# Attention scores on the 32 array rows of each head, three heads at a time, without the zero-padded query buffer

## Chip, cores and metric

The kernel runs on the 8 cores of one Trainium2 chip. Each core handles 8 of the 64 images, and no core waits for another. The metric is device microseconds of the slowest core, as a median of several runs.

## What is computed

A small vision tower over 64 images of 224 x 224 (196 tokens of width 192 each): patch embedding, a test-time-training attention, a mixture of 4 experts, causal attention with sinks and rotary positions, and a soft mixture of 64 experts. The change touches the causal attention alone (12 heads of 16 channels):

```python
q = _apply_rope(q, cos, sin)
k = _apply_rope(k, cos, sin)
scale = 1.0 / jnp.sqrt(jnp.float32(hd))
att = jnp.einsum('bhqd,bhkd->bhqk', q, k) * scale
causal = jnp.tril(jnp.ones((T, T), dtype=bool))
att = jnp.where(causal[None, None], att, -jnp.inf)
sink_col = jnp.broadcast_to(sinks.reshape(1, H, 1, 1), (B, H, T, 1))
att = jnp.concatenate([sink_col, att], axis=-1)
att = jax.nn.softmax(att, axis=-1)[..., 1:]
y = jnp.einsum('bhqk,bhkd->bhqd', att, v)
```

## The kernel before

One program with three long stages on each core. The first (patches, test-time training, 4 experts) works through the images in a software pipeline. The second, in the function `attention_dispatch_stage`, does the causal attention of image m together with the slot dispatch of image n = m - 1 (logits, weights, slot sums) and the front of image f = m + 1 (layer norm, q, k and v). The third runs the 64 soft experts. The order of the work is written out by hand for each engine, in the function `body` of `tensor`, `scalar`, `vector` and `gpsimd`; every engine goes through its list in order, and semaphores join them.

The 196 tokens are two tiles t of 98 (TP). The 12 heads are four groups g of three (GH); a head takes 32 of the 96 partitions of a group (SLOT), 16 with channels and 16 with zeros. For one image:

- `turn_qk` (PE, L1301) transposes q and k of all heads into PSUM banks 0 to 3, one bank a group. `qkT_out` (ACT, L1513, groups 0 and 1) and `qkT_half` (DVE, L1685, groups 2 and 3) copy them to SBUF: k to `kT` in one copy, q to `qT` in three, one for each head of the groups. `qT` has a copy of the group's 96 partitions for each head, in which only that head's 32 are ever written; the rest was zeroed once by POOL (`clear`, L1171). So a score matmul contracts 96 rows, of which 64 meet zeros.
- `scores` (PE, L1314) gives head j of a group bank j. It waits until the bank is free (`pT_done`, the copy of the transposed weights of the same head of the group before), multiplies for both token tiles (98 columns of keys for t = 0, 196 for t = 1, L1325; an fp32 matmul shows as two records), adds the causal mask twice (bf16, L1328), and signals the head.
- `peaks` (DVE, L1674 on) takes two maxima for each head and signals `npk_done`; `weights_exp` (ACT, L1533) takes the exponentials; `turn_scores` (PE, L1337) transposes the three blocks of a head; `weightsT_out` (ACT, L1542) copies them, after all exponentials of the group; `values` (PE, L1349 and L1350) multiplies by v, with the three heads of a group on 32 output partitions each.

PE's order in a loop iteration, around these: logits 0, turn_qk, logits 1, turn_weights 0, logits 2, scores 0, slot_sums 0, turn_scores 0, turn_weights 1, scores 1, logits 3, turn_scores 1, values 0, scores 2, slot_sums 1, turn_scores 2, values 1, turn_weights 2, scores 3, slot_sums 2, turn_scores 3, values 2 and 3, and then the transposes and projections of the end. DVE's order: column peaks 0, slot norm 3 of the image before, qkT_half, column peaks 1, peaks 0, column peaks 2, slot_stats 0 (L1740), peaks 1, slot norm 0, layer norm of f, column peaks 3, peaks 2, normalise, slot_stats 1, slot norm 1, peaks 3, then slot_stats 2, slot norm 2, the attention output and the end. For image 0, `turn_qk` and `scores` of group 0 are issued inside the last steps of the stage before (L592 on), and there is no slot work beside it; image 7 has no image f beside it.

Of the kernel before, what the change touches and what calls it, by code (L numbers as in the profile page):

```python
# [20 lines left out]
TOKENS = GRID * GRID  # L21
TT = 2
TP = TOKENS // TT
# [3 lines left out]
HEADS, HD = 12, 16  # L27
# [20 lines left out]
class Stage:  # L48
# [4 lines left out]
    def sb(self, name, shape, dt=F32):  # L53
        return self.ctx.enter_context(self.nc.sbuf_tensor(f"{self.name}_{name}", shape, dt, side=self.side))

    def sem(self, name):
        return self.nc.alloc_semaphore(f"{self.name}_{name}")
# [922 lines left out]
GH = 3  # L980
GROUPS = HEADS // GH
SLOT = 32
CAUSAL = TOKENS + TP
# [7 lines left out]
def attention_dispatch_stage(nc, ctx, a, H, ident, ps):  # L991
# [9 lines left out]
    sb, sem = st.sb, st.sem  # L1001
# [50 lines left out]
    rstd = sb("rstd", [TP, TT])  # L1052
    rot_c = sb("rot_c", [TP, TT, 2 * D])
    qk = sb("qk", [TP, TT, 2 * HEADS, SLOT])
    kT = sb("kT", [GH * SLOT, GROUPS, TOKENS])
    qT = sb("qT", [GH * SLOT, GROUPS, GH, TOKENS])
    v1 = sb("v1", [TP, TT, HEADS, SLOT])
    y_raw = sb("y_raw", [GH * SLOT, GROUPS, TOKENS])
    peak = sb("peak", [TP, TT, HEADS])
# [50 lines left out]
    qkT_done = sem("qkT_done")  # L1110
# [3 lines left out]
    pT_done = sem("pT_done")  # L1114
# [50 lines left out]
    def clear():  # L1165

        nc.gpsimd.memset(shift_w[:], 0.0)
        nc.gpsimd.memset(v1[:, :, :, HD + 1:], 0.0)
        nc.gpsimd.memset(v1[:, :, :, HD:HD + 1], 1.0)
        nc.gpsimd.memset(qk[:], 0.0)  # L1170
        nc.gpsimd.memset(qT[:], 0.0)  # L1171
        nc.gpsimd.memset(d_xn[0][:], 1.0)
        nc.gpsimd.memset(d_xn[1][:], 1.0)
        nc.gpsimd.memset(ones[:], 1.0)
        nc.gpsimd.memset(w_in[:], 0.0).then_inc(cleared, 1)
# [94 lines left out]
    def tensor(pe):  # L1270
# [44 lines left out]
        def scores(n, g):  # L1315

            if g == 0:
                pe.wait_ge(qkT_done, n * 2 + 2)
            for j in range(GH):
                h = g * GH + j  # L1320
                if h >= GH:
                    pe.wait_ge(pT_done, n * HEADS + (h - GH + 1))

                for t, o in ((0, ps[0:TP, j, 0:TP]), (1, ps[0:TP, j, TP:CAUSAL])):
                    nc.tensor.matmul(o, qT[:, g, j, t * TP:(t + 1) * TP], kT[:, g, 0:(t + 1) * TP],  # L1325
                                     start=t == 0, stop=True, skip_group_check=True)
                for m in (ps[0:TP, j, 0:TP], ps[0:TP, j, TOKENS:CAUSAL]):
                    mm = nc.tensor.matmul(m, ident_b[0:TP, 0:TP], mask_qk[:], start=False, stop=True, skip_group_check=True)  # L1328
                mm.then_inc(scores_psum, 1)
# [109 lines left out]
        def body(m, n, f, rest=False):  # L1439
# [7 lines left out]
            if not rest: scores(m, 0)  # L1447
            if B: slot_sums(n, 0)
            turn_scores(m, 0)
            if B: turn_weights(n, 1)  # L1450
            scores(m, 1)
            if B: logits(n, 3)
            turn_scores(m, 1)
            values(m, 0)
            scores(m, 2)
            if B: slot_sums(n, 1)
            turn_scores(m, 2)
# [41 lines left out]
    def scalar(act, mix_weights):  # L1499
# [13 lines left out]
        def qkT_out(n):  # L1513

            act.wait_ge(qkT_psum, n + 1)
            nc.scalar.copy(kT[:, 0:2], ps[0:GH * SLOT, 0:2, TOKENS:2 * TOKENS])
            for j in range(GH):
                rows = slice(SLOT * j, SLOT * (j + 1))
                ins = nc.scalar.copy(qT[rows, 0:2, j], ps[rows, 0:2, 0:TOKENS])
            ins.then_inc(qkT_done, 1)  # L1520

        def sink_exp(n):

# [66 lines left out]
        def body(m, n, f, rest=False):  # L1590

            B, C = n is not None, f is not None
            if B: d_xnT_out(n)
            if not rest: v_out(m)
            if B: d_exp(n, 0)
            if not rest: qkT_out(m)
            if B: d_weights_out(n, 0)
            if B: d_exp(n, 1)
            weights_exp(m, 0)
            weightsT_out(m, 0)  # L1600
            if B: d_weights_out(n, 1)
            if B: d_exp(n, 2)
            weights_exp(m, 1)
            weightsT_out(m, 1)
            weights_exp(m, 2)
            weightsT_out(m, 2)
            if B: d_weights_out(n, 2)
            if B: d_exp(n, 3)
            weights_exp(m, 3)
            y_raw_out(m, 0)  # L1610
            weightsT_out(m, 3)
            sink_exp(m)
            y_raw_out(m, 1)
            if B: d_weights_out(n, 3)
            if C: xnT_out(f)
            yT_out(m)
            if B: mix_exp(n)

        def tail(n):
# [8 lines left out]
            mix_exp(n)  # L1628

        return AttentionScalar(body, tail, xnT_out, v_out, qkT_out)  # L1630

    def vector(dve, mix_weights):
# [52 lines left out]
        def qkT_half(n):  # L1685

            dve.wait_ge(qkT_psum, n + 1)
            nc.vector.tensor_copy(kT[:, 2:4], ps[0:GH * SLOT, 2:4, TOKENS:2 * TOKENS])
            for j in range(GH):
                rows = slice(SLOT * j, SLOT * (j + 1))  # L1690
                ins = nc.vector.tensor_copy(qT[rows, 2:4, j], ps[rows, 2:4, 0:TOKENS])
            ins.then_inc(qkT_done, 1)

        every_t = sinks.unsqueeze(1).to_broadcast([TP, TT, HEADS])

# [103 lines left out]
        def body(m, n, f, rest=False):  # L1799
# [8 lines left out]
            if not rest: qkT_half(m)  # L1808
# [29 lines left out]
        def tail(n):  # L1838
# [4 lines left out]
            for q in range(1, QUARTERS):  # L1843
# [12 lines left out]
            assert own.n == DIS_STEPS  # L1856

        return AttentionVector(body, tail, fold_shift, lambda n: layernorm(n, Steps(dve, front_steps, n * FRONT_STEPS)), normalise, rotate, qkT_half,
                               peaks)

    return Attention(load=load, clear=clear, clear_rows=clear_rows, prepare=prepare, prepare_squares=prepare_squares, prepare_roots=prepare_roots,
                     sync=sync, gpsimd=gpsimd, tensor=tensor, scalar=scalar, vector=vector)

# [353 lines left out]
def build(nc, a, out):  # L2217

    slots_dram = nc.dram_tensor("slots", (128, IMAGES, ST * D), F32, kind="Internal").ap()
    outs_dram = nc.dram_tensor("slot_outs", (128, IMAGES, ST * D), F32, kind="Internal").ap()  # L2220
    with (
        nc.sbuf_tensor("h", [TP, IMAGES, TT * D], F32) as H,
        nc.sbuf_tensor("ident", [128, 128], F32) as ident,
    ):
        with ExitStack() as late:
            with ExitStack() as ctx:
                ps = ctx.enter_context(nc.psum_tensor("token_psum", [128, 8, 512], F32))
                attention = attention_dispatch_stage(nc, ctx, a, H, ident, ps)
                mix_weights, weights = token_stages(nc, a, H, ident, ps, attention, slots_dram, late)
            experts_combine_stage(nc, a, H, ident, mix_weights, slots_dram, outs_dram, weights, out)  # L2230
# [117 lines left out]
```

## Time and profile before

| | |
|---|---|
| median of 3 runs | 868.62 us (863.62 to 870.25) |
| span of the profiled execution, core 3, the slowest | 865.2 us (cores 852.7 to 865.2) |
| busy: PE, DVE, ACT, POOL | 723.5, 469.5, 320.5, 140.2 us |
| attention stage on core 3, from the first transposes of q and k to the end of image 7 | from 309 to about 636 us |
| score matmuls (L1325) and masks (L1328) | 384 and 192 records, 313 to 597 us |

Busy times of PE are those of pipelined matmuls, whose ends are modelled: a record of 196 fp32 columns shows 328 ns, while records follow each other every 165 ns or so. What one costs is therefore read from the starts of successive lines. Spans of an engine's waiting are read from the gap ahead of an instruction.

### The profile page before, as it was taken

What the parts mean: (1) busy time and instruction counts of PE and PEld (TensorE: products, weight loads), DVE (VectorE), ACT (ScalarE), POOL (GpSimd) and SP (SyncE); (2) the same over time, 40 slices, a digit from 0 to 9 for tenths busy, and PEclk for the clock granted to TensorE, in tenths of its full rate; (3) what the DMA queues carried; (4) which work ended last, traced back from release to release, by engine and by line L of the source; (5) the groups of instructions that cost most, each with busy time, mean ns of one, the idle gap of its engine ahead of it and who ended that gap; (6) DMA issues with size and microseconds to landing.
All of it is one profiled execution on the core that took longest, in us unless ns stands there. A gap on an engine that the chain in (4) does not pass through costs nothing.

```text
span 865.2 us, 13440 instructions; the slowest of 8 cores (852.7 to 865.2 us)
## 1 busy us (share of the span) xinstructions
PE 723.5 (84%) x5176; PEld 652.3 (75%) x5176; DVE 469.5 (54%) x1578; ACT 320.5 (37%) x788; POOL 140.2 (16%) x119
## 2 busy tenths in 40 slices
PE   1022659999999898999999999998849999998998
PEld 0010448788887886879888887987839999898998
DVE  2022334766666663889889898987651222222343
ACT  0001113343343144557585664856423333333000
POOL 2001454344555300001010011000100000000000
PEclk7555678999999998999999999999869999999999
DMA  1020100000000007000000000000066999999671
GB/s 38 27 69 33 45 21 10 11 10 10 1 1 1 1 4 226 1 2 38 37 3 37 2 37 2 37 37 2 37 182 193 289 299 312 289 300 260 163 205 36
DMA packets 36568, 71.59 MB, mean 83 GB/s; under 512 B 2288, under 2 KB 31638, under 8 KB 32631
## 3 DMA queue, kind: packets, MB, share of 16 engines
q1 hardware_dynamic: 27417, 64.04, 25.1%
q10 hardware_dynamic: 9088, 6.69, 2.7%
q8 instruction: 41, 0.67, 0.3%
q14 instruction: 22, 0.18, 0.1%
HBM read 56.54 MB, written 13.79 MB: 81 GB/s over the span
## 4 chain that ended last, share of the span: by engine, by line
PE 56%; DVE 19%; DMA 9%; SPq 7%; POOL 3%; issue 2%; ACT 1%; another core or an unknown queue 1%; DVEq 0%; POOLq 0%; ACTq 0%
PE exp_psum L2055 8%; PE exp_psum L2067 5%; SPq L281 5%; PE token_psum L1392 5%; PE exp_psum L2091 5%; PE token_psum L1325 4%; PE token_psum L427 4%; DMA expw_x<-slots 4%; PE token_psum L526 3%; PE token_psum L512 3%; PE token_psum L1434 3%; DMA exp_x<-slots 3%; DMA ad_mhalf<-in_mhalf 2%; PE token_psum L85 2%; DVE ad_slot_in L1756 2%
## 5 line engine op out<-in xcount | busy, mean ns | idle before, releaser
L2164 DVE COPY exp_y<-exp_psum 128x384 f32<-128x384 f32 x32 | 16.3, 552 | 122.6 <-PE exp_psum L2067 122.6
L1533 ACT ACTIVATE ad_weights<-token_psum,ad_npk 98x98 f32<-98x98 f32 x192 | 59.8, 393 | 16.3 <-DVE ad_npk L1682 16.2
L1325 PE MATMUL token_psum<-ad_kT,ad_qT 96*98 96x196 f32 (+1 forms) x384 | 63.1, 299 | 0.0
L2055 PE MATMUL exp_psum<-exp_xT,expw_w 97*128 97x128 f32 (+1 forms) x528 | 62.2, 278 | 0.0
L2055 PEld LDWEIGHTS exp_psum<-exp_xT,expw_w 97*128 97x128 f32 (+1 forms) x528 | 61.5, 195 | 0.0
L427 PE MATMUL token_psum<-tm_w_in,tm_xnT 96*98 96x384 f32 (+3 forms) x128 | 39.8, 461 | 23.7 <-ACT tm_xnT L620 23.7
L1392 PE MATMUL token_psum<-ad_d_xnT,ad_phi 96*128 96x196 f32 x256 | 51.1, 346 | 0.6 <-ACT ad_d_xnT L1558 0.6
L1239 POOL TENSOR_TENSOR ad_s_rstd<-ad_s_veps,ad_mhalf 128x2 f32<-128x2 f32 x32 | 22.3, 695 | 179.1 <-DVE ad_s_veps L1748 179.1
L1434 PE MATMUL token_psum<-ad_d_xn,ad_d_weights 98*128 98x193 f32 x256 | 50.6, 336 | 0.0
L2119 ACT ACTIVATE exp_xT<-exp_psum,expw_shift,expw_gain 96x128 f32<-96x128 f32 x64 | 23.9, 449 | 71.6 <-PE exp_psum L2040 71.6
L526 PE MATMUL token_psum<-tm_moe,tm_hidT 97*98 97x192 f32 (+1 forms) x256 | 47.4, 327 | 3.4 <-DVE tm_acc L861 2.1
L427 PEld LDWEIGHTS token_psum<-tm_w_in,tm_xnT 96*98 96x98 f32 (+1 forms) x128 | 23.0, 186 | 35.7 <-issue 35.1
L512 PE MATMUL token_psum<-tm_m_xnT,tm_moe 97*96 97x196 f32 (+1 forms) x256 | 49.7, 343 | 0.0
L2137 ACT ACTIVATE exp_hid<-exp_psum 128x512 f32<-128x512 f32 x48 | 28.7, 597 | 47.7 <-PE exp_psum L2055 47.7
L526 PEld LDWEIGHTS token_psum<-tm_moe,tm_hidT 97*98 97x98 f32 (+1 forms) x256 | 41.0, 165 | 6.5 <-issue 6.4
L1392 PEld LDWEIGHTS token_psum<-ad_d_xnT,ad_phi 96*128 96x128 f32 x256 | 44.1, 199 | 1.9 <-ACT ad_d_xnT L1558 1.9
L2067 PE MATMUL exp_psum<-expw_w,exp_hid 128*128 128x192 f32 x264 | 44.7, 326 | 0.0
L512 PEld LDWEIGHTS token_psum<-tm_m_xnT,tm_moe 97*96 97x96 f32 (+1 forms) x256 | 42.4, 170 | 1.4
L1434 PEld LDWEIGHTS token_psum<-ad_d_xn,ad_d_weights 98*128 98x128 f32 x256 | 42.0, 192 | 1.8 <-issue 1.0
L1325 PEld LDWEIGHTS token_psum<-ad_kT,ad_qT 96*98 96x98 f32 x384 | 41.5, 166 | 1.7 <-ACT ad_weightsT L1542 0.2
L2067 PEld LDWEIGHTS exp_psum<-expw_w,exp_hid 128*128 128x128 f32 x264 | 42.7, 190 | 0.0
L315 POOL TENSOR_TENSOR tm_zrstd<-tm_zvar,tm_mhalf 98x24 f32<-98x24 f32 x8 | 33.3, 4162 | 54.3 <-DVE tm_zvar L730 54.3
(243 smaller groups left out, 1545.0 us busy)
## 6 DMA issues: line engine op xcount, KB each, us to landing
expw_w<-in_soft_w SPq DMA_DIRECT2D x22, 1152.0 KB, 8.7
exp_w<-in_soft_w SPq DMA_DIRECT2D x10, 1152.0 KB, 9.5
slot_outs<-exp_y ACTq DMA_DIRECT2D x16, 384.0 KB, 11.7
slots<-ad_slot_in SPq DMA_DIRECT2D x7, 768.0 KB, 3.3
expw_x<-slots SPq DMA_DIRECT2D x11, 384.0 KB, 10.3
com_y<-slot_outs SPq DMA_DIRECT2D x4, 768.0 KB, 7.9
com_y_first<-slot_outs SPq DMA_DIRECT2D x4, 672.0 KB, 9.2
exp_x<-slots SPq DMA_DIRECT2D x5, 384.0 KB, 10.4
```

Source lines behind the costliest of these rows:

```text
L281: sp.dma_start(dst, src).then_inc(weights_in, 16)
L315: nc.gpsimd.tensor_tensor(out[:], x[:], mhalf[:, 0:x.shape[1]], ALU.pow).then_inc(done, 1)
L427: mm = nc.tensor.matmul(o, xnT[f.b][0:K, c, t * TP:(t + 1) * TP], w_in[0:K, c, lo:hi], start=c == 0, stop=c == 1)
L512: mm = nc.tensor.matmul(HB[e % 2][0:DP, o * TOKENS:(o + 1) * TOKENS], w_1[0:K, c, e, o * DP:(o + 1) * DP], m_xnT[0:K, c], start=c == 0, st ...
L526: mm = nc.tensor.matmul(YB[0:TP, t * D:(t + 1) * D], hidT[e % 2][0:K, c, t * TP:(t + 1) * TP], w_2[0:K, c, e], start=c == 0, stop=c == 1)
L1325: nc.tensor.matmul(o, qT[:, g, j, t * TP:(t + 1) * TP], kT[:, g, 0:(t + 1) * TP], start=t == 0, stop=True, skip_group_check=True)
L1392: mm = nc.tensor.matmul(ps[0:128, cols_bank(n, q), s * TOKENS:(s + 1) * TOKENS], phi[:, c, (2 * q + s) * 128:(2 * q + s + 1) * 128], d_xnT ...
L1434: mm = nc.tensor.matmul(ps[0:128, sums_bank(n, q), s * (D + 1):(s + 1) * (D + 1)], d_weights[q % 2][:, t, s * 128:(s + 1) * 128], d_xn[n % ...
L1533: ins = nc.scalar.activation(weights[:, j, columns], ps[0:TP, j, columns], ACT.Exp, bias=npk[:, t, h:h + 1])
L2055: mm = nc.tensor.matmul(ps[0:128, 2 + m, e * ROWS:(e + 1) * ROWS], w_1[k % BUFS][0:K, e, c, m * 128:(m + 1) * 128], xT[k % 2][0:K, c, e], ...
L2067: mm = nc.tensor.matmul(ps[0:ROWS, y_bank(k) + e // 2, (e % 2) * D:(e % 2 + 1) * D], hid[k % 2][:, m, e], w_2[k % BUFS][:, e, m], start=m ...
L2091: mm = nc.tensor.matmul(o, mix_weights[0:rows, n, j, tokens], slots[:, j], start=j == 0 and t == 0, stop=part == "all" and j == ST - 1, sk ...
```

## The change

`qT` and `kT` become the two halves of one buffer `qkT` with q and k of a group side by side on the group's 96 partitions, as `turn_qk` leaves them in PSUM. One copy on ACT and one on DVE, of 784 columns each, take the place of four on either. A score matmul takes the 32 partitions of its head alone from both operands, so that it uses 32 rows of the array. The order in `scores` changes: the three heads for t = 0, then the three for t = 1, then the masks of head 0, 1 and 2, each head signalled behind its masks. And there is one wait for a group, for the copies of all three heads of the group before, in place of one for each head. The zeroing of `qT` on POOL is gone, and 9.4 KB a partition become 6.3 KB for both.

```diff
-    kT = sb("kT", [GH * SLOT, GROUPS, TOKENS])
-    qT = sb("qT", [GH * SLOT, GROUPS, GH, TOKENS])
+    qkT = sb("qkT", [GH * SLOT, GROUPS, 2 * TOKENS])
+    qT, kT = qkT[:, :, 0:TOKENS], qkT[:, :, TOKENS:2 * TOKENS]
...
-        nc.gpsimd.memset(qT[:], 0.0)
...
             if g == 0:
                 pe.wait_ge(qkT_done, n * 2 + 2)
+            if g > 0:
+                pe.wait_ge(pT_done, n * HEADS + g * GH)
+            for t, columns in ((0, slice(0, TP)), (1, slice(TP, CAUSAL))):
+                for j in range(GH):
+                    rows = slice(SLOT * j, SLOT * (j + 1))
+                    nc.tensor.matmul(ps[0:TP, j, columns], qT[rows, g, t * TP:(t + 1) * TP], kT[rows, g, 0:(t + 1) * TP],
+                                     start=t == 0, stop=True, skip_group_check=True)
             for j in range(GH):
-                h = g * GH + j
-                if h >= GH:
-                    pe.wait_ge(pT_done, n * HEADS + (h - GH + 1))
-
-                for t, o in ((0, ps[0:TP, j, 0:TP]), (1, ps[0:TP, j, TP:CAUSAL])):
-                    nc.tensor.matmul(o, qT[:, g, j, t * TP:(t + 1) * TP], kT[:, g, 0:(t + 1) * TP],
-                                     start=t == 0, stop=True, skip_group_check=True)
                 for m in (ps[0:TP, j, 0:TP], ps[0:TP, j, TOKENS:CAUSAL]):
                     mm = nc.tensor.matmul(m, ident_b[0:TP, 0:TP], mask_qk[:], start=False, stop=True, skip_group_check=True)
                 mm.then_inc(scores_psum, 1)
...
-            nc.scalar.copy(kT[:, 0:2], ps[0:GH * SLOT, 0:2, TOKENS:2 * TOKENS])
-            for j in range(GH):
-                rows = slice(SLOT * j, SLOT * (j + 1))
-                ins = nc.scalar.copy(qT[rows, 0:2, j], ps[rows, 0:2, 0:TOKENS])
-            ins.then_inc(qkT_done, 1)
+            nc.scalar.copy(qkT[:, 0:2], ps[0:GH * SLOT, 0:2, 0:2 * TOKENS]).then_inc(qkT_done, 1)
...
-            nc.vector.tensor_copy(kT[:, 2:4], ps[0:GH * SLOT, 2:4, TOKENS:2 * TOKENS])
-            for j in range(GH):
-                rows = slice(SLOT * j, SLOT * (j + 1))
-                ins = nc.vector.tensor_copy(qT[rows, 2:4, j], ps[rows, 2:4, 0:TOKENS])
-            ins.then_inc(qkT_done, 1)
+            nc.vector.tensor_copy(qkT[:, 2:4], ps[0:GH * SLOT, 2:4, 0:2 * TOKENS]).then_inc(qkT_done, 1)
```

## Rows read from the trace of the kernel before

**Rows 1.** Spans and mean granted TensorE clock of the cores.

```profile
core 0: 852.7 us, clock 0.956
...
core 3: 865.2 us, clock 0.919
```

**Rows 2.** Busy by stage, one image: us, PE, PEld, DVE, ACT, POOL, PEclk, DMA, GB/s.

```profile
427.80:465.30 37.50, 36.75 (x308) 32.01 (x307) 33.06 (x122) 23.81 (x65) 4.17 (x6) 1.00 0.06 23
```

**Rows 3.** Chain that ended last, same image: start us, us, what.

```profile
427.62 1.35 PE token_psum L1311 x16
...
444.83 0.63 DVE ad_s_stats L1740 x2
...
456.10 0.54 PE token_psum L85 x4
...
464.85 1.35 PE token_psum L1311 x16
```

**Rows 4.** Timeline of PE: start us, us, engine, line, operation, out<-in, count.

```profile
432.03 0.67 PE L1325 MATMUL token_psum<-ad_kT,ad_qT 96*98 96x98 f32 x4
...
436.53 0.67 PE L1325 MATMUL token_psum<-ad_kT,ad_qT 96*98 96x98 f32 x4
437.04 0.26 PE L1328 MATMUL token_psum<-ad_mask_qk,ad_ident_b 98*98 98x98 bf16 x2
...
438.41 1.56 PE L1392 MATMUL token_psum<-ad_d_xnT,ad_phi 96*128 96x196 f32 x8
...
440.65 0.55 PE L1349 MATMUL token_psum<-ad_weightsT,ad_v 98*32 98x196 f32 x6
441.01 0.36 PE L1350 MATMUL token_psum<-ad_weightsT,ad_v 98*32 98x98 f32 x6
441.30 0.75 PE L1325 MATMUL token_psum<-ad_kT,ad_qT 96*98 96x98 f32 x4
```

**Rows 5.** Timeline of DVE, same image (idle before, and its releaser, in brackets).

```profile
430.17 1.69 DVE L1691 COPY ad_qT<-token_psum 32x392 f32<-32x392 f32 x3
...
437.33 0.26 DVE L1679 TENSOR_REDUCE ad_peak<-token_psum 98x1 f32<-98x98 f32 x1 [0.41 <-PE token_psum L1328]
...
442.18 0.26 DVE L1679 TENSOR_REDUCE ad_peak<-token_psum 98x1 f32<-98x98 f32 x1
```

**Rows 6.** Timeline of ACT, same image.

```profile
430.41 1.45 ACT L1519 COPY ad_qT<-token_psum 32x392 f32<-32x392 f32 x3
...
433.97 1.77 ACT L1533 ACTIVATE ad_weights<-token_psum,ad_npk 98x98 f32<-98x98 f32 x6
435.73 1.02 ACT L1542 COPY ad_weightsT<-token_psum 98x294 f32<-98x294 f32 x3
...
438.21 1.81 ACT L1533 ACTIVATE ad_weights<-token_psum,ad_npk 98x98 f32<-98x98 f32 x6
```

**Rows 7.** Timeline of ACT in image 0, and of DVE in images 0 and 7.

```profile
321.93 1.02 ACT L1542 COPY ad_weightsT<-token_psum 98x294 f32<-98x294 f32 x3 [0.45 <-PE token_psum L1337]
...
323.26 0.26 DVE L1679 TENSOR_REDUCE ad_peak<-token_psum 98x1 f32<-98x98 f32 x1 [0.85 <-PE token_psum L1328]
...
593.81 0.63 DVE L1740 BATCH_NORM_STATS2 ad_s_stats<-token_psum 128x6 f32<-128x192 f32 x2 [0.65 <-PE token_psum L1434]
```

**Rows 8.** Busy by stage in image 0 (columns as above), and PE's timeline there.

```profile
331.70:336.60 4.90, 4.22 (x42) 3.16 (x39) 2.08 (x10) 3.25 (x11) 0.00 (x0) 1.00 1.04 327
...
338.00:340.00 2.00, 1.97 (x13) 2.00 (x14) 0.00 (x0) 0.48 (x1) 0.00 (x0) 0.50 0.94 249
...
338.03 0.86 PE L85 MATMUL token_psum<-ident,ad_xn 98*96 98x98 f32 x4 [0.70 <-ACT ad_y_raw L1547]
```

**Rows 9.** Timeline of POOL at the start.

```profile
2.64 2.06 POOL L1171 MEMSET ad_qT<- 96x2352 f32 x1
```

## What I expect, before the change has run

> **What bounds the kernel now.** I read the spans of the cores first: the slowest, core 3, sets the time [rows 1]. Then the busy time by stage: in the attention stage one image lasts 37.2 us, PE is busy for nearly all of it at a granted clock of 1.00 (the 2.4 GHz level), and DVE for 33 of it [rows 2]. A busy PE is no proof that PE sets the end, so I read the chain that ended last over one image [rows 3]. It changes hands in the middle. From 427.62 to 444.83 every piece is PE's, back to back; from 444.83 to 456.10 it is DVE's; after that PE and DVE take turns, until the next image starts at 464.85. The score groups 0, 1 and 2 lie in the first part, group 3 in the second. The question is therefore when DVE can start the slot statistics that stand at 444.83: it gets to them only after the peaks of group 2. I followed PE, DVE and ACT through this loop [rows 4 to 6], then the first and the last image, which have other neighbours [rows 7], the clock [rows 8] and POOL [rows 9].
>
> **How a group runs now.** The first score record of group 1 starts at 436.53, its mask at 437.04, the next line at 438.41 [rows 4]: one head's four records take 0.51, all three heads with masks 1.88. The first peak starts at 437.33 [rows 5], a lag of 0.80 from the first record, 0.29 of it behind the mask's start. In group 2, which comes right behind the value products, the lag is 442.18 - 441.30 = 0.88. The peaks of three heads and the exponentials behind them end at 438.21 + 1.81 = 440.02 [rows 6], 2.69 after the first peak. Three copies (1.02) then bring the transposed weights back. Groups 0 and 1 start 436.53 - 432.03 = 4.50 apart, because PE's own work fills that time.
>
> **The change, part by part.**
>
> *Scores.* The trace before has no matmul on row groups. Its nearest row is the value products, three heads on three column groups: twelve records with, for each head, the columns of one head's scores (two of 196, two of 98). They take 441.30 - 440.65 = 0.65 [rows 4], where three heads one after another would take 3 x 0.51 = 1.53. So groups of the array do run side by side, and I take 0.65 for the twelve score records too. That leaves 0.65 + 3 x 0.09 for the masks (0.09 for two: 438.41 - 436.53 is three times 0.51 + 0.09 and a little) and about 0.15 for entering: some 1.1 in place of 1.88, 0.8 less on PE for each group, 25 us over 32 groups.
>
> What counts for the end is the lag to the first peak, however, and it grows: no head is finished before all are, and the masks come behind all twelve. I take 0.65 + 0.29 + 0.06 = 1.00 in place of 0.80 or 0.88 (0.06 is most of the 0.08 by which group 2 lags today, where weights of 98 columns cannot be loaded ahead across the switch). Bounds: 0.51 + 0.29 + 0.03 = 0.83 if switching costs nothing, 1.53 + 0.29 = 1.82 if row groups run one after another. I stay near the lower end because the value products are the row it resembles most. I also take 0.10 for entering the row groups where PE is not waiting (group 0), as part of the 0.14 that 0.65 stands above 0.51.
>
> The trace shows a cost at the switch: 0.65 against 0.51, and 0.88 against 0.80. The Trainium skill (TensorEngine Tiling, Key Properties) says that changing the tiling mode, not just the tile, drains the engine, which speaks against a change that goes into another mode and out again 32 times; by that rule the sum is the one below, and without any such cost it would be about nil (the 0.83 case). For row groups themselves no row stands; the skill (TensorE: Matmul & The Clock Gate, Part 3) states 3.07 times for four tiles of 32 rows, by which three heads would take, as an estimate, 0.51 x 4 / 3.07 = 0.66.
>
> *The wait.* Today the first head of a group waits for the copy of one head of the group before; now PE waits for all three copies, with slot sums, logits, transposes and values queued behind it. For an image in the loop:
> - Group 0 starts at 432.03 as before. First peak 432.03 + 0.10 + 1.00 = 433.13; exponentials end 2.69 later, 435.82 (435.74 today); copies 436.84; group 1 starts, 0.05 for the semaphore, at 436.89, 0.36 late.
> - First peak of group 1 at 437.89, exponentials end 440.58, copies with 0.05 at 441.65. PE's last transposes and the value products of group 0 end about then too. Group 2 starts at 441.65 in place of 441.30.
> - First peak of group 2 at 442.65 in place of 442.18, 0.47 late. DVE's next work follows without a gap, so the slot statistics start about 0.45 late. From there DVE sets the pace as before, its peaks of group 3 not waiting (scores end earlier than DVE comes). So 0.45 an image, for the six images in the loop (1 to 6): 2.7 us.
>
> The 0.8 saved on PE becomes idle time ahead of each group.
>
> *First and last image.* Group 0 of image 0 lies in a stretch of the MoE stage that PE fills, so its 0.8 counts. But group 1 then waits for the copies: 321.93 + 1.02 + 0.05 - 0.8 = 322.20, and its first peak comes at 323.20 against 323.26 [rows 7]. The next two groups lose 1.00 - 0.88 each. Sum +0.2. In image 7 DVE waits 0.65 for the slot sums at 593.81 [rows 7]; their shorter queue saves about 0.2 there.
>
> *Copies of q and k.* Three copies of 32 rows take 1.69 on DVE [rows 5] and 1.45 on ACT [rows 6]; they go, and the remaining copy grows from 392 to 784 columns, by about as much as one more (0.48, 0.36). DVE and ACT win about 1.2 and 1.0. Worth nothing: DVE next takes the column peaks and then waits for group 0, whose start PE sets at 432.03; it only waits longer. If PE reached group 0 more than 1 us earlier, these copies would be what it waits for.
>
> *The zeroing.* 2.06 us on POOL at 2.64 [rows 9], while the first loads are still on their way; POOL's next work needs those. Nothing. No DMA is moved, and neither is an order on the queues of SP and POOL.
>
> *Clock.* In image 0, which has no slot work between its groups, PE is busy 4.22 of 4.90 and at clock 1.00; after the last group and a wait of 0.70 it stands at 0.50, the 1.2 GHz level, where four transposes take 0.86 and not 0.54 [rows 3, 8]. With the change PE idles about 2.2 of each 4.8 there. I reckon that the fall may come up to three groups earlier; at half clock a group's scores, last transposes and values cost about 1.4 more, so 0 to 4.2, and I take 2.
>
> **Sum.** 2.7 + 0.2 - 0.2 + 2 = +4.7 us on the profiled span of 865.2, which lies inside the three runs shown (863.62 to 870.25) and 3.4 below their median. On that median: 868.6 + 4.7 = 873.
>
> **Rivals.**
> - *Row groups run one after another* (lag 1.82). Group 1 would start 1.1 late, group 2 1.9, its first peak 2.8; 2.8 x 6, with 2.1 in image 7 and 3.4 in image 0, is 22 us: 891. For it: no row shows row groups. Against it: the value products' 0.65.
> - *They overlap in part*, for instance because the twelve weight loads go one after another (lag 1.4): half of that, about 883 with the clock.
> - *Switching is free* (lag 0.83): group spacing 4.6, hardly above 4.50; about 868.
> - *PE's saving reaches the end*: the first part of the chain is PE's alone [rows 3], so three groups at 0.8 give 2.4 an image, 15 us over the loop and image 0: 853. That is the one that ends faster. It decides if a group's loop, lag + 2.69 + 1.07, is under 4.50, a lag under 0.74; the lower bound of 0.83 already excludes that, unless peaks, exponentials or copies also get shorter. DVE's 33 of 37.2 speak against it too [rows 2].
> - *The clock falls inside the loop*: if PE ran at 1.2 GHz through one image, its 33 us of work would need some 30 more. PE still works nine tenths of the time there.
>
> **How the numbers follow.** Forecast 0.62 (868 to 878, 0.08 of it above 877.3), free switch 0.10, partial overlap 0.12, serial 0.09, PE's saving 0.05, clock 0.02. One per cent is about what a measurement of this kernel can tell from no change. Within it: 0.54 + 0.10 = 0.64; slower 0.08 + 0.12 + 0.09 + 0.02 = 0.31; faster 0.05. The range takes in the forecast, the free switch and partial overlap and leaves out serial groups, the gain and the clock, 0.16, with some room for the spread of the runs below: 864 to 887.
>
> **What would show it.** Twelve score records of a group start within about 0.1 of each other in threes, and the first mask follows some 0.7 after the first; if 1.5, they are serial. The first peak lags 1.0 behind the first score. PE waits on ACT's copies ahead of groups 1 and 2, DVE on PE ahead of groups 0 and 1. Image 37.6 to 37.7 in place of 37.2. The qk copies are one on each engine, about 1.0 and 0.8. The prediction is wrong if images get shorter, which would mean that peaks start earlier than I reckon, or if the granted clock in the loop leaves 1.00.

## The result: 877.5 us, and the profile after

The changed kernel takes 877.5 us (median of 4 runs, 876.7 to 880.7); the kernel before, on the same chip, 868.6. The ratio on record is 1.0125, 95% interval 1.0079 to 1.0172 (the two medians alone give 1.0103): slower by about 1%, and inside the range given, 4.5 above the predicted time. Totals and ratios in this document are of runs in the chip's faster state alone; those in its slower one, in which the cores of a die show a lower clock, are left out.

The spans of the cores after, against [rows 1]:

```profile
core 2: 859.5 us, clock 0.958
...
core 7: 878.9 us, clock 0.902
```

Core 7 sets the time. Busy by stage on it (us, PE, PEld, DVE, ACT, POOL, PEclk, DMA, GB/s): image 0, the part of image 0 at the lower clock, and one image of the loop, which answers to [rows 2]:

```profile
309.50:357.30 47.80, 40.28 (x273) 30.23 (x272) 19.50 (x75) 17.89 (x49) 1.39 (x2) 0.71 0.36 104
...
327.00:352.00 25.00, 21.37 (x138) 15.37 (x137) 6.31 (x27) 8.11 (x25) 0.51 (x1) 0.50 0.60 173
...
432.30:469.87 37.57, 35.40 (x304) 27.28 (x302) 31.60 (x118) 23.19 (x62) 4.18 (x6) 1.00 0.06 23
```

Here lie the two losses that the runs below take apart. In the loop, at a clock of 1.00, an image lasts 0.3 longer. (On core 6 alone the lower clock comes back in image 1, from 352.0 to 362.3, and that image takes 41.15 in place of 37.4; in three of the runs below it does so on one core as well.) Image 0 spends 25 us and more at 0.50, where [rows 8] had a granted clock of 1.00 until 338.0. From the first q/k transpose of image 0 to that of image 1, every core after takes 47.1 to 48.2 us. Before, two cores took 44.0 (the slowest, core 3, is one of them), one 40.9 and five 39.8 to 39.9. The lower clock lasts 20 to 27 us after, and lasted 10.2 us on the two cores with 44.0 before.

The chain of waits over the same image of the loop, core 7, against [rows 3]:

```profile
432.48 1.35 PE token_psum L1310 x16
...
437.06 0.69 PE token_psum L1323 x12
437.74 0.24 PE token_psum L1327 x2
438.00 0.26 DVE ad_peak L1674
...
438.76 1.93 ACT ad_weights L1528 x6
440.69 0.96 ACT ad_weightsT L1537 x3
441.65 0.04 issue
441.69 0.76 PE token_psum L1323 x12
...
470.03 1.35 PE token_psum L1310 x16
```

The part that was PE's alone up to 444.83 now goes through a whole round of group 0: scores, masks, DVE's peaks, ACT's exponentials, ACT's copies, and only then the scores of group 1. What PE saves therefore does not count, and what a round takes does. The image is 470.03 - 432.48 = 37.55 long, before 464.85 - 427.62 = 37.23.

PE's timeline in this image, with a group of image 0 at half clock on top, against [rows 4]:

```profile
328.26 1.31 PE L1323 MATMUL token_psum<-ad_qkT 32*98 32x98 f32 x12
329.50 0.73 PE L1327 MATMUL token_psum<-ad_mask_qk,ad_ident_b 98*98 98x98 bf16 x6
...
436.99 0.76 PE L1323 MATMUL token_psum<-ad_qkT 32*98 32x98 f32 x12
437.67 0.47 PE L1327 MATMUL token_psum<-ad_mask_qk,ad_ident_b 98*98 98x98 bf16 x6
437.98 1.54 PE L1433 MATMUL token_psum<-ad_d_xn,ad_d_weights 98*128 98x193 f32 x8
...
446.48 0.76 PE L1323 MATMUL token_psum<-ad_qkT 32*98 32x98 f32 x12
...
452.52 0.47 PE L1327 MATMUL token_psum<-ad_mask_qk,ad_ident_b 98*98 98x98 bf16 x6
```

From the first score to the first mask is 437.67 - 436.99 = 0.68, and the next line stands 0.99 behind the first score, in place of 1.88 before. The twelve records start in threes, 0.006 to 0.008 apart within a three: the row groups do run side by side. At half clock the same step takes 329.50 - 328.26 = 1.24.

DVE's timeline (idle before, and its releaser, in brackets), against [rows 5]:

```profile
434.56 0.96 DVE L1683 COPY ad_qkT<-token_psum 96x784 f32<-96x784 f32 x1
...
438.00 0.26 DVE L1674 TENSOR_REDUCE ad_peak<-token_psum 98x1 f32<-98x98 f32 x1 [1.54 <-PE token_psum L1327]
...
442.70 0.26 DVE L1674 TENSOR_REDUCE ad_peak<-token_psum 98x1 f32<-98x98 f32 x1 [0.62 <-PE token_psum L1327]
...
447.49 0.26 DVE L1674 TENSOR_REDUCE ad_peak<-token_psum 98x1 f32<-98x98 f32 x1
...
449.98 0.62 DVE L1731 BATCH_NORM_STATS2 ad_s_stats<-token_psum 128x6 f32<-128x192 f32 x2
...
452.02 0.86 DVE L1747 TENSOR_SCALAR ad_slot_in<-token_psum,ad_s_mv,ad_s_rstd 128x192 f32<-128x192 f32 x2 [0.81 <-POOL ad_s_rstd L1238]
452.85 0.26 DVE L1674 TENSOR_REDUCE ad_peak<-token_psum 98x1 f32<-98x98 f32 x1
```

The lag from first score to first peak is 1.01 in group 0 (438.00 - 436.99) and in group 2 (447.49 - 446.48). DVE, done with its shorter copy and the column peaks, idles 1.54 ahead of group 0. The exponentials of a group still end 2.69 behind its first peak (438.00 to 438.76 + 1.93), as before.

### The profile page after: what moved, and what is told of

It is laid out like the page before. It is cut to its first block, busy times and chain, and to the rows that moved or that the text cites. A ratio compares the mean times of both kernels' runs of the same rounds, so it can differ in the third digit from the quotient of the medians.

```text
span 878.9 us, 13391 instructions; the slowest of 8 cores (859.5 to 878.9 us)
## 1 busy us (share of the span) xinstructions
PE 723.2 (82%) x5176; PEld 624.4 (71%) x5176; DVE 459.7 (52%) x1554; ACT 315.0 (36%) x764; POOL 138.2 (16%) x118
## 4 chain that ended last, share of the span: by engine, by line
PE 49%; DVE 22%; DMA 10%; SPq 7%; ACT 5%; POOL 3%; issue 3%; another core or an unknown queue 1%; DVEq 0%; POOLq 0%; ACTq 0%
PE exp_psum L2046 7%; SPq L281 5%; PE exp_psum L2082 5%; PE exp_psum L2058 4%; PE token_psum L1391 4%; PE token_psum L427 4%; ACT ad_weights L1528 3%; DMA expw_x<-slots 3%; PE token_psum L526 3%; PE token_psum L512 3%; DMA exp_x<-slots 3%; PE token_psum L1323 2%; DMA ad_mhalf<-in_mhalf 2%; PE token_psum L85 2%; DVE ad_peak L1675 2%
## 5 line engine op out<-in xcount | busy, mean ns | idle before, releaser
L1336 PE MATMUL token_psum<-ident,ad_weights 98*98 98x98 f32 x288 | 45.2, 272 | 13.2 <-ACT ad_weights L1528 12.4
L1433 PE MATMUL token_psum<-ad_d_xn,ad_d_weights 98*128 98x193 f32 x256 | 51.3, 339 | 0.2
L1336 PEld LDWEIGHTS token_psum<-ident,ad_weights 98*98 98x98 f32 x288 | 26.5, 133 | 31.8 <-ACT ad_weights L1528 31.5
```

What stands on the lines that cost most here:

```text
L1336: mm = nc.tensor.transpose(ps[0:TP, j, columns], weights[:, j, columns], ident[0:TP, 0:TP])
L1433: mm = nc.tensor.matmul(ps[0:128, sums_bank(n, q), s * (D + 1):(s + 1) * (D + 1)], d_weights[q % 2][:, t, s * 128:(s + 1) * 128], d_xn[n % ...
```

## Experiments

All are small edits of the changed kernel, unless it says the kernel before. "Loop" is the time from the first q/k transpose of one image to that of the next, for images 2 to 6, which agree within 0.15 on all cores of a run, but for the run with head-by-head scores.

**Clock or lag.** Additional matmuls in PE's waits of image 0, and there alone. They multiply the constant `phi` into an unused PSUM bank; nothing reads the result.

```diff
+        def fill(count, columns):
+            for _ in range(count):
+                nc.tensor.matmul(ps[0:128, 4, 0:columns], phi[:, 0, 0:128], phi[:, 0, 0:columns], start=True, stop=True)
...
             scores(m, 1)
+            if rest: fill(4, 196)
```

(the same behind scores 2 and 3, three behind the last values, two behind `turn_y`, one behind the last projection and one behind `d_turn_x`)

> The changed kernel, with extra matmuls on PE in image 0 alone (four of 196 fp32 columns behind the scores of groups 1 to 3, some behind the last values and the projections), into a bank that nobody reads there; nothing else differs. Theory (the granted clock falls in image 0 because PE has too little to do there): it stays at 1.00 from 322 to 350 us, image 0 (first transposes of q and k to the next image's) takes about 40 to 41 us in place of 47.8, and the time falls by 5 to 7 us, to 870 to 873. Rival (image 0 is long because of the lag and the wait, and the clock is a side effect): image 0 stays at 46 or more, time 876 or more.

Measured: 869.7 us, ratio to the kernel before 1.0025 (0.9999 to 1.0050). PE's timeline and the busy times on core 7:

```profile
305.40 1.51 PE L1310 MATMUL token_psum<-ident,ad_qk 98*96 98x98 f32 x16
...
319.62 1.56 PE L1333 MATMUL token_psum<-ad_phi 96*128 96x196 f32 x8
...
345.96 1.26 PE L1310 MATMUL token_psum<-ident,ad_qk 98*96 98x98 f32 x13
```

```profile
327.00:332.00 5.00, 4.49 (x48) 3.27 (x49) 2.07 (x10) 3.09 (x11) 0.00 (x0) 1.00 1.01 321
```

Image 0 is 345.96 - 305.40 = 40.6 long, as on every core of this run, and its clock stays at 1.00. More work for PE made the kernel 7.8 us faster. So image 0's clock is most of the loss. What is left, about 2 us (0.0025 x 868, with an interval from 0 to 4), fits the loop's 0.33 x 6 = 2.0.

The kernel before with the same, but one matmul of 98 columns behind the scores:

> The kernel before, with extra matmuls in image 0 alone (one of 98 columns behind the scores of groups 1 to 3, some behind the last values and the projections). Theory: on cores whose clock falls at 338 us today image 0 shrinks from 44.0 to about 40; on the others nothing changes; time 0 to 4 us below before, 865 to 869. Rival (extra work only delays PE): 1 us or more above before, with image 0 at 41 or more on every core.

Measured: 866.3 us, ratio 0.9969 (0.9928 to 1.0009), image 0 at 40.2 on every core, loop 37.2. The fall at 338 goes here too, but it had touched only some cores for 10 us, and the gain can hardly be told from none. With the clock held in both kernels, image 0 differs by 40.6 - 40.2 = 0.4.

**The order of the heads.** The 32-row matmuls, head by head as before the change, each head with its own wait and its masks behind it:

```diff
-            for t, columns in ((0, slice(0, TP)), (1, slice(TP, CAUSAL))):
-                for j in range(GH):
-                    rows = slice(SLOT * j, SLOT * (j + 1))
+            for j in range(GH):
+                rows = slice(SLOT * j, SLOT * (j + 1))
+                if g > 0:
+                    pe.wait_ge(pT_done, n * HEADS + ((g - 1) * GH + j + 1))
+                for t, columns in ((0, slice(0, TP)), (1, slice(TP, CAUSAL))):
```

> The changed kernel, with the order and the waits of before: head by head, two score matmuls and two masks, one wait a head; still 32 rows and one copy an engine. So no three heads side by side, and three switches a group each way. Theory (switching costs about 0.2 each way together, and what counts for the end is when the third head's peak can start): a group takes 2.6 to 2.8 us on PE in place of 1.88 before and 1.0 after, the first peak lags 1.0, the third head's mask comes 2.7 behind the first score; an image in the loop takes 38.5 to 39.5 us (37.2 before, 37.55 after), time 880 to 888. In image 0 PE is busy as before, so the clock should fall later than at 322, as before at 338 or not at all. Rival A (switching is free, the order of heads and masks is the whole loss): an image 37.2 or less, time at or below before. Rival B for the clock (32 rows count less than 96 for it, not PE's waiting): it falls at 322 to 325 here too.

Measured: 981.7 us, ratio 1.132 (1.119 to 1.146), far outside. PE's timeline at full clock, and the busy times before the clock falls on this core (at 480.1), across the fall and behind it, core 4; last, two heads of the kernel before, core 3:

```profile
471.09 0.74 PE L1323 MATMUL token_psum<-ad_qkT 32*98 32x98 f32 x4
...
471.99 0.74 PE L1323 MATMUL token_psum<-ad_qkT 32*98 32x98 f32 x4
...
473.68 1.54 PE L1432 MATMUL token_psum<-ad_d_xn,ad_d_weights 98*128 98x193 f32 x8
```

```profile
462.00:472.00 10.00, 9.86 (x67) 8.15 (x65) 8.44 (x26) 4.65 (x12) 1.39 (x2) 1.00 0.20 79
472.00:482.00 10.00, 10.00 (x70) 8.11 (x68) 8.22 (x36) 7.14 (x21) 0.95 (x2) 0.91 0.01 2
482.00:492.00 10.00, 10.00 (x49) 7.43 (x47) 4.39 (x20) 3.18 (x10) 0.44 (x1) 0.50 0.00 0
```

```profile
441.97 0.71 PE L1325 MATMUL token_psum<-ad_kT,ad_qT 96*98 96x98 f32 x4
...
442.61 0.71 PE L1325 MATMUL token_psum<-ad_kT,ad_qT 96*98 96x98 f32 x4
```

The cost of switching came out as expected: a head takes 471.99 - 471.09 = 0.90 where it took 442.61 - 441.97 = 0.64 in the kernel before, so about 0.25 for going into a 32-row tile and out again; three heads take 2.59. The Trainium skill (TensorEngine Tiling, Key Properties) has the engine drain when the tiling mode changes. This trace agrees in so far as each change has a price. The miss is the clock. It falls to half again and again inside the loop, on all cores, in images of 43 to 55 us, although PE had been busy for 9.86 of 10 us and then without a break when it fell. In image 0 it fell between 323 and 329 on every core, close to the 322 to 325 of rival B, and on seven cores also for 3.4 us that began between 311 and 316. PE's waiting cannot be the only thing that lowers it.

**Rows or waiting.** So the additional matmuls of image 0 again, in the same places and as many, but over 32 rows:

```diff
-                nc.tensor.matmul(ps[0:128, 4, 0:columns], phi[:, 0, 0:128], phi[:, 0, 0:columns], start=True, stop=True)
+                nc.tensor.matmul(ps[0:128, 4, 0:columns], phi[0:32, 0, 0:128], phi[0:32, 0, 0:columns], start=True, stop=True)
```

> The changed kernel with the additional matmuls in image 0 of the run that took 869.8 us (same places, same count, same 196 columns), but over 32 array rows instead of 96. If it was TensorE's waiting alone that lowered the clock in image 0, these keep it as the others did: image 0 at 40.6 us, total at 870. If 32-row matmuls do not hold the clock however few the pauses are, as the loop of the run with head-by-head scores suggests, the granted clock still goes to half in image 0, the additional matmuls then take twice as long, and image 0 stays at 46 us or more: total 877 or above.

Measured: 881.1 us, ratio 1.0139 (1.0094 to 1.0184). PE's timeline and the busy times, core 1:

```profile
322.64 1.59 PE L1333 MATMUL token_psum<-ad_phi 32*128 32x196 f32 x8
...
328.68 2.97 PE L1333 MATMUL token_psum<-ad_phi 32*128 32x196 f32 x8
```

```profile
327.00:332.00 5.00, 5.00 (x29) 3.96 (x30) 2.47 (x11) 1.92 (x6) 0.00 (x0) 0.50 0.98 294
```

At full clock eight such records take 1.59, those over 96 rows 1.56: PE was as busy in both runs. With 96 rows the clock stays, with 32 it falls (325.8 on this core), and image 0 takes 50.1 us on six of the eight cores, longer than with no additional matmuls at all. The fall comes 17.5 behind the image's first transpose; on the same core of the changed kernel it came 17.8 behind it. So filling PE's pauses does not hold the clock by itself. Of two runs that differ in nothing but the rows of these matmuls, one holds it. Whether it is the rows as such, or the changes of tile size that matmuls of 32 rows bring with them, these runs do not separate.

**What a longer lag costs.** The first query tile's scores issued three times over, which lengthens each group:

```diff
-            for t, columns in ((0, slice(0, TP)), (1, slice(TP, CAUSAL))):
+            for t, columns in ((0, slice(0, TP)), (0, slice(0, TP)), (0, slice(0, TP)), (1, slice(TP, CAUSAL))):
```

> The changed kernel with each t = 0 score matmul issued three times (same result), which puts 0.33 us more between a group's first score and its masks. Theory (the lag to the first peak is on the loop that sets the end, once for each of groups 0, 1 and 2, and PE's own time is not): an image in the loop takes 3 x 0.33 = 1.0 us more, 38.5, and the time 7 to 9 us more than the changed kernel, about 885. Rival (DVE's own work sets the image and PE has time to spare): an image 37.6 to 37.8, time within 2 us of the changed kernel.

Measured: 888.4 us, ratio 1.0255 (1.0187 to 1.0324), loop 38.94 and at full clock. PE's timeline, core 3:

```profile
437.95 1.10 PE L1323 MATMUL token_psum<-ad_qkT 32*98 32x98 f32 x24
438.99 0.47 PE L1327 MATMUL token_psum<-ad_mask_qk,ad_ident_b 98*98 98x98 bf16 x6
```

From the first score to the first mask is 438.99 - 437.95 = 1.04, which is 0.36 more than in the changed kernel, a little above the 0.33 intended. The image is 38.94 - 37.55 = 1.39 longer, nearly four times 0.36 and not three times: group 3 counts as well. In the changed kernel its masks (452.52) and DVE (done with 452.02 + 0.86) are ready for its first peak at the same moment, so any more lag shows there too. The lag is on the path, and its price is the lag itself.

**The wait for three heads.** One wait per head again, the order kept:

```diff
-            if g > 0:
-                pe.wait_ge(pT_done, n * HEADS + g * GH)
...
+                    if g > 0 and t == 0:
+                        pe.wait_ge(pT_done, n * HEADS + ((g - 1) * GH + j + 1))
```

> The changed kernel, with the waits of the score matmuls on the weight copies put back to one per head in the first query tile (the order of the matmuls stays tile by tile, three heads in each). If the wait for all three heads of a group is what makes the loop longer, the scores start earlier and the loop falls to 37.2 us an image or less, with the total 2 us or more under the changed kernel's 877.5. If the heads of a group come free so close together that the third one sets the end in either form (my theory: the last head's copy is what the first peak waits for in any case), the loop stays at 37.5 +/- 0.1 us and the total at 877 +/- 3.

Measured: loop 37.55, no gain. That is what was expected if the third head's copy decides in either form. The total is 881.2, ratio 1.0161 (1.0080 to 1.0241), which its interval does not tell from the changed kernel's 1.0125, though it is 1 above the expected bound.

**The copies.** Four copies per engine, as before the change, with the scores of the changed kernel:

```diff
-            nc.scalar.copy(qkT[:, 0:2], ps[0:GH * SLOT, 0:2, 0:2 * TOKENS]).then_inc(qkT_done, 1)
+            nc.scalar.copy(kT[:, 0:2], ps[0:GH * SLOT, 0:2, TOKENS:2 * TOKENS])
+            for j in range(GH):
+                rows = slice(SLOT * j, SLOT * (j + 1))
+                ins = nc.scalar.copy(qT[rows, 0:2], ps[rows, 0:2, 0:TOKENS])
+            ins.then_inc(qkT_done, 1)
```

(and the same for groups 2 and 3 on DVE)

> The changed kernel's scores, but q and k copied out of PSUM by four copies per engine as in the kernel before instead of one, so qkT is ready about 1.1 us later. The prediction gave the saved 1.2 us of VectorE and 1.0 us of ScalarE no worth on the path. By it the loop is 37.5 to 37.6 us an image and the total within 2 us of the changed kernel's 877.5. Rival: the saved copies are on the path, and the change without them is worse by their length: loop 38.5 us, total 6 to 8 us above the changed kernel.

Measured: loop 37.6 in place of 37.55, so by the loop the saved copies are worth at most 0.1 an image, where the rival said 1. The total is 881.9, ratio 1.0150 (1.0086 to 1.0213): 2 above what was expected, but again not to be told from the changed kernel's, so the verdict rests on the loop.

**The scores earlier.** One line moved, so that the shorter copies are used:

```diff
-            if B: logits(n, 2)
             if not rest: scores(m, 0)
+            if B: logits(n, 2)
```

> The changed kernel, with the scores of the next image's first group issued ahead of the last logits of the image before instead of behind them (one line moved). The operands are ready about 1.2 us earlier than before the change, and VectorE idles 1.5 us ahead of the first peak. If the late first peak costs that idle time, the loop falls by about 1 us to 36.3 to 36.6 us an image; image 0 stays at 47 to 48 us with its half clock, and the total comes to 870 to 872. Rival: the idle time only moves to another wait, behind the logits which are now later; then the loop stays at 37.5 and the total at 877.

Measured: 873.5 us, ratio 1.0072 (1.0033 to 1.0111); loop 36.85, so 0.7 an image, where 0.9 to 1.2 was expected. PE's and ACT's timelines, core 7:

```profile
430.88 1.51 PE L1310 MATMUL token_psum<-ident,ad_qk 98*96 98x98 f32 x16
...
434.33 0.76 PE L1323 MATMUL token_psum<-ad_qkT 32*98 32x98 f32 x12
...
436.73 1.47 PE L1433 MATMUL token_psum<-ad_d_xn,ad_d_weights 98*128 98x193 f32 x8
438.04 0.92 PE L1336 MATMUL token_psum<-ident,ad_weights 98*98 98x98 f32 x9
...
439.56 0.76 PE L1323 MATMUL token_psum<-ad_qkT 32*98 32x98 f32 x12 [0.16 <-ACT ad_weightsT L1537]
```

```profile
438.49 1.01 ACT L1537 COPY ad_weightsT<-token_psum 98x294 f32<-98x294 f32 x3 [0.46 <-PE token_psum L1336]
```

Group 0's scores come 1.2 earlier (3.45 behind the q/k transposes, 4.67 in the changed kernel), those of group 1 only 0.7 (8.68 for 9.37). ACT is done with the exponentials and waits 0.46 for transposes that stand behind logits and slot sums on PE. Half of the rival was true: a part of the idle time only moved.

The same line moved in the kernel before:

> The kernel before, with its scores of the next image's first group issued ahead of the last logits, as in the run with the moved line. If it is the change's single copies of q and k that made room for that move, it brings nothing here: the padded copies end 4.41 us after the image's first q/k transpose, where the logits of before leave off, so TensorE would stand idle for about 1 us and the logits come behind; loop 37.2 us an image or up to 0.6 longer, total 868 to 873. Rival: the move alone is worth its 0.7 us an image also here (loop 36.5, total 863 to 865), and the change has no part in it.

Measured: 875.2 us, ratio 1.0081 (1.0011 to 1.0150), loop 38.5 in place of 37.2, worse than both theories had it. PE's timeline, core 1:

```profile
424.84 1.51 PE L1311 MATMUL token_psum<-ident,ad_qk 98*96 98x98 f32 x16
...
429.30 0.75 PE L1325 MATMUL token_psum<-ad_kT,ad_qT 96*98 96x98 f32 x4 [1.06 <-DVE ad_qT L1691]
```

PE stands idle for 1.06 until DVE's copies are done, with logits and slot sums behind it. So group 0's scores come no earlier (4.46 behind the q/k transposes, 4.57 in the kernel before), and those of group 1 come 1.25 later (10.32 for 9.07), which is what the image pays. The copies that the change saves are thus worth nothing in its own order, and the moved line has PE waiting for them. That they alone decide whether the better order is one is not shown: the moved line with the changed scores and the old copies was not run.

**Masks ahead of the scores.**

```diff
+            for j in range(GH):
+                if g > 0:
+                    pe.wait_ge(pT_done, n * HEADS + ((g - 1) * GH + j + 1))
+                for s, m in enumerate((ps[0:TP, j, 0:TP], ps[0:TP, j, TOKENS:CAUSAL])):
+                    nc.tensor.matmul(m, ident_b[0:TP, 0:TP], mask_qk[:], start=s == 0, stop=True, skip_group_check=True)
             for t, columns in ((0, slice(0, TP)), (1, slice(TP, CAUSAL))):
...
+            mm.then_inc(scores_psum, GH)
```

> The changed kernel, with the six mask matmuls of a group issued ahead of its score matmuls instead of behind them, each pair as soon as its own head's bank is free, so that those of two heads lie in the time of the weight copies. By the lag theory the first peak of groups 1 to 3 then follows the third copy by about 0.9 us instead of 1.0, while group 0, which has nothing to hide them in, gains nothing: loop 37.2 to 37.4 us an image, total 1 to 2 us under the changed kernel. Rival: the masks' second change between 32-row and full matmuls costs what they save, loop 37.5.

Measured: 879.2 us, ratio 1.0141 (1.0094 to 1.0188), loop 37.9, outside both. PE's and DVE's timelines, core 3:

```profile
439.92 0.51 PE L1322 MATMUL token_psum<-ad_mask_qk,ad_ident_b 98*98 98x98 bf16 x6
440.36 0.76 PE L1326 MATMUL token_psum<-ad_qkT 32*98 32x98 f32 x12
```

```profile
441.17 0.26 DVE L1674 TENSOR_REDUCE ad_peak<-token_psum 98x1 f32<-98x98 f32 x1 [0.64 <-PE token_psum L1326]
```

The lag from first score to first peak does fall to 441.17 - 440.36 = 0.81. But the masks now take 0.44 ahead of the scores: from the first mask the peak is 1.25 away. Counted from the image's first transpose, the first peak comes 0.07 later than in the changed kernel in group 0, 0.10 in group 1 and 0.30 in group 2. Group 1, whose masks lie in part in the copies' time, thus breaks even. Group 2 loses 0.20, since it follows the values and waits for no copy.

**A version that beats both.** First the moved line and image 0's additional matmuls together:

> The early scores of the run with the moved line and, in image 0 alone, the additional matmuls that kept the clock from falling there. If the two effects are separate and add up (loop minus 1 us an image, image 0 minus 7 us), the total is 863 to 865, under both kernels (869 and 877). Rival: the early scores bring nothing, and it lands at the 870 of the additional matmuls alone.

Measured: 867.0 us, ratio 0.9982 (0.9932 to 1.0032). Image 0 takes 40.6 as expected, the loop 36.9, so it gains 0.7 an image and not 1. The total is 2 above what was expected and cannot be told from the kernel before. Then ten and eight matmuls more in PE's two waits of image 7:

```diff
             turn_back(m)
+            if not C: fill(10, 196, 2)
...
             if B: slot_sums(n, 3, (0,))
+            if not C: fill(8, 196, 2)
             d_turn_x(m)
```

> The kernel with early scores and additional matmuls in image 0, and also additional matmuls in the two waits of TensorE at the end of the last image (2.2 us for the normalised sum, 2.0 us for the next normalisation, both seen in the run without them), behind which the granted clock is at half for 13.7 us while 24 logit matmuls take 6.78 us instead of 4.0. By the clock theory that stretch goes, image 0 stays at 40.6, the loop at 36.9, and the time from the last image's first transpose to the end falls by 4 to 6 us from 281 to 289: total 861 to 865, 0.5 to 1% under the kernel before. Rival: the stretch that follows is bound by VectorE and the slot exchange, and the total stays at the 867 to 870 of the run without them.

Measured: 861.8 us, ratio 0.9932 (0.9900 to 0.9964): 0.7% under the kernel before, by the medians 6 us, and 16 under the changed one. PE's timeline at the logits of image 7, without (first fence) and with these matmuls, core 3 of both:

```profile
604.75 6.78 PE L1396 MATMUL token_psum<-ad_d_xnT,ad_phi 96*128 96x196 f32 x24
```

```profile
603.46 4.25 PE L1396 MATMUL token_psum<-ad_d_xnT,ad_phi 96*128 96x196 f32 x24
```

The last slot sum comes 48.7 us after image 7's first transpose, without them 52.6 on this core: 3.9 less (on core 7, where it came at 51.0, 2.3 less). The 4 to 6 expected for the time from that transpose to the end is not seen: the end lies 281.5 to 289.8 us after it, and lay 281.5 to 289.3 after it without them on seven of the cores. What comes behind the last slot sum varies from core to core by more than the gain. The kernel before was not run with the matmuls of image 7. So how much of the 0.7% is the change's own is open; its images in the loop are 37.23 - 36.86 = 0.37 shorter, 2.2 us for six.

## Why the prediction was right or wrong

*Scores side by side, 0.65: right.* 0.68 to the first mask. The estimate from the Trainium skill (TensorE: Matmul & The Clock Gate, Part 3), 0.66, is as near (0.02 away), and the rivals of serial and of partly overlapping groups are gone. That switching is free is ruled out too, by the 0.25 for a head and by the lag. A group on PE takes 0.99 where 1.1 was said; 0.89 a group is saved, and worth nothing in this order, also as said.

*Lag 1.00: right*, 1.01, and so was the step from it to the next group. Against the image's first transpose (427.62 before, 432.48 after, as the chains have it; the timelines, from which the runs with the moved line are counted, begin it 0.16 earlier), [rows 4, 5] give the delays:

| | predicted | measured |
|---|---|---|
| scores of group 0 (entering) | 0.10 | 4.51 - 4.41 = 0.10 |
| scores of group 1 | 0.36 | 9.21 - 8.91 = 0.30 |
| first peak of group 1 | 0.56 | 10.22 - 9.71 = 0.51 |
| scores of group 2 | 0.35 | 14.00 - 13.68 = 0.32 |
| first peak of group 2 | 0.47 | 15.01 - 14.56 = 0.45 |
| slot statistics | 0.45 | 17.50 - 17.21 = 0.29 |
| image | 0.45 | 37.55 - 37.23 = 0.32 |

*Slot statistics 0.45 late: too much by 0.16.* I said that DVE's work follows there without a gap. Before, it had one:

```profile
444.10 0.66 DVE L76 TENSOR_SCALAR ad_xn<-h,ad_mv,ad_rstd 98x192 f32<-98x192 f32 x2
```

The normalisation ahead of the statistics ended at 444.10 + 0.66 = 444.76 and they began at 444.83 [rows 3], where DVE instructions that wait for nothing start about 0.08 before the last one's end. They had waited 0.15 for PE's slot sums, and that slack took up a third of the delay. So the loop's term is 2.0, not 2.7. The peaks of group 3 do not wait, as predicted, but nothing is to spare. (The stretch from 444.83 to 456.10 that I called DVE's holds two pieces of POOL, of 0.70 each; after, they take 0.71.)

*Copies worth nothing: right* in this order. They are 0.96 and 0.81 long, shorter by 1.2 and 1.0, as said. The sentence that they would be waited for if PE reached group 0 more than 1 us earlier came true in the kernel before, with the moved line: PE waits 1.06 for them there.

*Clock, bounds 0 to 4.2, 2 taken: the step that failed.* The fall came 13.2 earlier (324.8 for 338.0), about three groups, as far as I had allowed, and cost 47.8 - 44.0 = 3.8 against the core that had already fallen before. I took the middle of a range whose upper end was the case. I also reckoned on the profiled core alone: six cores had not fallen to speak of, now all eight do, and take 7 to 8 us more; any of them can be the slowest. And the mechanism that I named, PE idle between the groups of image 0, is not enough. With those pauses filled by matmuls over 32 rows the clock fell just as early, and with head-by-head scores it fell in the loop although PE did not pause. Matmuls over 96 rows held it. Each score matmul of the change uses a third of the rows that it used before.

*Image 7, -0.2: wrong sign.* Its last slot sum came 51.3 to 51.4 us after its first transpose on all cores but one, and now comes 51.6 to 53.0; the cores with 53.0 have 13.7 us at half clock there, core 3 before had 6.8. In image 0 the lag cost 0.4, by the two runs that hold the clock there, where I had said 0.2.

Together on core 7 against core 3 before: 2.0 + 3.8 + 1.6 = 7.4, beside 8.9 between the medians. The two profiled spans differ by more, 878.9 - 865.2 = 13.7: 0.3 lies ahead of image 0 and 6.0 behind the last slot sum. From there to the end the cores took 230 to 237 us before and 230 to 243 after, and no run explains that. The forecast of "within 1%" was the likeliest and missed, by the ratio, by a quarter of a per cent. The range held, but in part by luck: it reached to 887 to take in partly overlapping groups, not because the clock was sized right. PE's saving reaching the end, the rival on the other side, is refuted in this order. With the line moved, an image is 0.7 shorter than in the changed kernel and 0.4 shorter than in the kernel before; how much of that is PE's saving and how much the shorter copies was not separated. The clock inside the loop, given 0.02, stays at 1.00 in this kernel but for 10 us in image 1 on one core. I had named such a fall as a sign that the prediction is wrong. The run with head-by-head scores shows how near it was for all cores.

## What to carry to other kernels

A faster engine gives nothing where a round through other engines sets the pace: reckon the lag from its first instruction to the first one that waits for it, and look at what a grouping does to that lag. When a change takes work away from TensorE ahead of a stage that it fills only in part, price that whole stage at half clock, on all cores, and see whether the work that is left uses few rows: here filling the pauses helped with matmuls over 96 rows and not with those over 32. Time freed on a side engine may be worth nothing until the order is changed to use it; try the order with the change and without it.

## What the runs showed that I had not expected

- With 32-row matmuls one at a time, the granted clock fell to half in a loop in which PE hardly waited: it was busy for 9.86 of 10 us before and 10.00 of 10 across the fall, and the total is 13% longer. Three of them side by side, even with those of the first tile issued three times, left images 2 to 6 at 1.00.
- Eighteen matmuls in two waits of PE, whose result nothing reads, brought image 7's last slot sum forward by up to 3.9 us, and nineteen in image 0 took about 7 off that one.
- Going into a 32-row tile and out again costs about 0.25 us for a head: 0.90 for 0.64.
